# Front of the expert routing moved into the steps of the second feed-forward stage, and its router product with x stationary

**Profiler page.** The page is one execution under the profiler, slowest core; times in us unless marked ns, Lnnn a source line. Parts: engine busy times, 40 slices in busy tenths (PEclk is TensorE's granted clock), DMA queues, the critical chain, the costliest instruction groups (busy, mean ns, idle before and its releaser), DMA issues. The chain is left out here.

```text
span 1389.4 us, 34803 instructions
## 1 busy us (share of the span) xinstructions
PE 1266.2 (91%) x10236; PEld 1076.5 (77%) x10236; DVE 967.1 (70%) x4100; ACT 765.4 (55%) x1805; POOL 764.8 (55%) x1010
## 2 busy tenths in 40 slices
PE   7899999998686689999869999999999876999998
PEld 5667777777645578888759999998988765888887
DVE  6678888878676445655548777888888764555554
ACT  2388888884382234444337666776676542444443
POOL 2288888884424445555325556565686534245443
PEclk9999999998787899999979999999999998999999
DMA  5199970000021112221122122121221012112221
GB/s 146 43 274 271 270 223 0 0 3 1 18 97 39 38 30 30 29 31 30 14 49 57 48 51 51 45 52 49 54 62 46 24 44 66 34 30 31 29 31 15
DMA packets 102887, 85.27 MB, mean 61 GB/s; under 512 B 10791, under 2 KB 90505, under 8 KB 102490
## 3 DMA queue, kind: packets, MB, share of 16 engines
q1 hardware_dynamic: 84084, 65.51, 17.2%
q0 software_dynamic: 17280, 16.17, 6.8%
q10 hardware_dynamic: 1382, 1.83, 0.5%
HBM read 20.92 MB, written 45.78 MB: 48 GB/s over the span
## 5 line engine op out<-in xcount | busy, mean ns | idle before, releaser
L1973 POOL TENSOR_TENSOR attn_z<-attn_top,attn_z 128x256 f32<-128x256 f32 x256 | 154.2, 613 | 35.2 <-DVE attn_top L1923 34.6
L1923 DVE CUSTOM_DVE_ANT_0 attn_z<-banks,rel_bias 128x128 f32<-128x128 f32 (+1 forms) x512 | 147.3, 353 | 23.3 <-PE banks L2056 18.0
L2492 POOL TENSOR_TENSOR ret_rotated<-ret_twins 128x512 f32<-128x512 f32 x64 | 82.1, 1282 | 133.0 <-DVE ret_twins L2402 132.9
L2006 ACT ACTIVATE attn_prob<-banks 128x384 f32<-128x384 f32 x256 | 111.6, 488 | 20.8 <-PE banks L2066 14.4
L997 DVE SCALAR_TENSOR_TENSOR moe_block_act<-banks,moe_block_weights,moe_block_gated 128x128 f32<-128x128 f32 x276 | 77.7, 344 | 64.5 <-ACT moe_block_gated L1052 37.3
L1542 DVE SCALAR_TENSOR_TENSOR moe_block_act<-banks,moe_block_weights,moe_block_gated 128x128 f32<-128x128 f32 x276 | 77.7, 344 | 62.9 <-ACT moe_block_gated L1636 38.2
L2555 ACT ACTIVATE ret_normed<-banks,ret_head_shift,ret_head_rstd 128x128 f32<-128x128 f32 x256 | 96.3, 458 | 45.6 <-DVE ret_head_shift L2426 45.2
L2066 PE MATMUL banks<-ident,attn_z 128*128 128x128 f32 x768 | 111.2, 280 | 0.7
L2066 PEld LDWEIGHTS banks<-ident,attn_z 128*128 128x128 f32 x768 | 82.2, 140 | 20.8 <-issue 14.2
L2587 PE MATMUL banks<-ret_x_hi,ret_hi 128*128 128x256 f32 x256 | 84.8, 331 | 1.9 <-ACT ret_gate L2548 1.0
L1589 POOL DMA_INDIRECT out<-moe_block_y,moe_taken x37 | 58.5, 1580 | 46.5 <-ACT moe_block_y L1646 34.4
(11 more groups left out here) (359 smaller groups left out, 4090.0 us busy)
## 6 DMA issues: line engine op xcount, KB each, us to landing
slots<-moe_pad SPq DMA_DIRECT2D x12, 2560.0 KB, 23.5
ret_twins<-ret_twins SPq DMA_DIRECT2D x256, 64.0 KB
moe_stage<-in_moe_w SPq DMA_DIRECT2D x4, 576.0 KB, 5.8
bias_reversed<-scratch SPq DMA_DIRECT2D x1, 2048.0 KB, 10.2
y_rows<-moe_pad SPq DMA_DIRECT2D x1, 2048.0 KB, 9.3
back_of_seq<-y_rows SPq DMA_DIRECT2D x16, 128.0 KB, 2.3
out<-x_res SPq DMA_DIRECT2D x8, 256.0 KB
ret_stage<-in_ret_w SPq DMA_DIRECT2D x16, 96.0 KB, 2.0
```

The costliest lines, as they stand in the source:

```text
L1923: last = dve.tensor_tensor_reduce(out=z[:, s, cols], in0=ps_s[:, i, cols], in1=bias, scale=1.0, scalar=-3.0e38, op0=ALU.add, op1=ALU.max, ...
L1973: pool.tensor_tensor(z[:, s, P:WIDTH], top[:, s, 1:2].to_broadcast([P, WIDTH - P]), z[:, s, P:WIDTH], ALU.subtract).then_inc(shifted1, 1)
L2006: act.activation(prob[:, slot(k, i), :], ps_p[:, i % 2, 0:WIDTH], ACT.Exp, scale=-1.0).then_inc(prob_ready, 1)
L2492: pool.tensor_tensor(rotated[:, k % 2], twins[:, k % 2, 0], twins[:, k % 2, 1], ALU.add).then_inc(rotated_ready, 1)
```

**Old kernel.**

| | before |
|---|---|
| time, median of 3 | 1389.11 us |
| profiled execution: its own time / its span | 1391.2 us / 1389.4 us |
| PE busy | 1266.2 us (91%) |
| DVE busy | 967.1 us (70%) |
| ACT busy | 765.4 us (55%) |
| POOL busy | 764.8 us (55%) |
| mean granted TensorE clock | 0.96 |

**Task.**

```python
x = x + 0.5 * ffn(layernorm(x))         # base product + low-rank experts, softmax over 8 gates
x = x + attention(layernorm(x))         # 16 heads of 8, relative bias, causal
x = x + 0.5 * ffn(layernorm(x))         # the second feed-forward stage
x = x + 0.5 * moe(layernorm(x))         # the stage whose routing is changed
x = x + retention(layernorm(x))
x = x + 0.5 * moe(layernorm(x))

def moe(h):
    scores = sigmoid(h @ router_w.T)    # 16 experts in 4 groups
    # the best 2 groups, in them the best 4 experts; their scores normalised, times 2.5
    # each token: sum of its 4 experts' silu(h gate) * (h up) down, weighted,
    # plus two shared experts that see every token
```

**Change tried.** The front of the routing becomes a class of its own (RouteHead), whose pieces are called in the steps of ffn2, with three steps more for the last groups. The router product takes x as the stationary operand and the router's 16 columns as the moving one, so the logits come out by token and are copied to SBUF once. One PSUM bank takes the transposes and one the logits, where the front before had two of each. The splits of the experts' weights move from steps 4 to 7 to steps 0 to 3. The loads of the retention's weights, and the splits behind them, go to moe_blocks. To make room, tensors of attention and of the routing share one arena.

```diff
         def beside(engine, which):
-            return [(1, in_last_iteration(engine, GROUPS // U, split[2], split[which]))] if split else []
+            return [(1, in_first_iteration(engine, GROUPS // U, split[2], split[which]))] if split else []
...
+class RouteHead:
...
+        ps_t, ps_logit = banks[:, 6, :], banks[:, 7, 0:GROUP * MOE_E]
...
+        def vector(dve):
+            def shift_of(g, _):
...
+                dve.wait_ge(rstd_done, g + 1)
+                dve.scalar_tensor_tensor(shift[:, at], mv[:, at, 0], -1.0, rstd[:, at], ALU.mult, ALU.mult).then_inc(shift_done, 1)
+            def layernorm(g, _):
+                dve.wait_ge(after_ffn, g + 1)
...     # 4 bn_stats, wait, 4 bn_aggr, as before
+            def split_x(g, _):
+                dve.wait_ge(x_hi_ready, g + 1)
+                dve.tensor_tensor(x_lo[:, g, :], ps_t, x_hi[:, g, :].bitcast(F32), ALU.subtract).then_inc(x_split, 1)
+            return Steps(dve, GROUPS, 1, [(-1, shift_of), (0, layernorm), (-2, split_x)])
...
+            return Steps(pool, GROUPS, 1, [(0, set_tokens), (0, inverse_std)])
...
+            return Steps(act, GROUPS, 1, [(-2, copy_x_hi), (-1, normalise), (-3, copy_logits)])
...
+            def router(g, _):
...
+                for j in range(GROUP):
+                    hi, lo = (part[:, g, j * P:(j + 1) * P] for part in (x_hi, x_lo))
+                    out = ps_logit[:, j * MOE_E:(j + 1) * MOE_E]
+                    pe.matmul(out, hi, r_hi, start=True, stop=False)
+                    pe.matmul(out, hi, r_lo, start=False, stop=False)
+                    last = pe.matmul(out, lo, r_hi, start=False, stop=True)
+                last.then_inc(routed, 1)
+            return Steps(pe, GROUPS, 1, [(-2, transpose_x), (-3, router)])
...
     # moe_route
-            def router(g):
...
-                pe.matmul(out, r_hi, x_hi[:, g, :], start=True, stop=False)
-                pe.matmul(out, r_hi, x_lo[:, g, :], start=False, stop=False)
-                pe.matmul(out, r_lo, x_hi[:, g, :], start=False, stop=True).then_inc(routed, 1)
-            def transpose_logits(g):
...
             def sigmoid(s):
-                act.wait_ge(logits_transposed, (s + 1) * SEG // GROUP)
-                act.activation(exp_l[:, :, :], ps_logit(s), ACT.Exp, scale=-1.0).then_inc(score_ready, 1)
+                act.activation(exp_l[:, :, :], logits[:, s * SEG:(s + 1) * SEG, :], ACT.Exp, scale=-1.0).then_inc(score_ready, 1)
...
     # moe_blocks
         def _(sync):
+            background(sync)
...
-                if s % 2 == 0 and s // 2 < split[2]:
-                    split[1](pool, s // 2)
+                if s % 2 == 0 and 1 <= s // 2 <= split[2]:
+                    split[1](pool, s // 2 - 1)
...
     # front_phase
-LOOPS = 6
+LOOPS, HEAD_STEPS = 6, GROUPS + 3
...
         def _(dve):
-            for n in range(GROUPS):
+            route = head.vector(dve)
+            for n in range(HEAD_STEPS):
+                route.at(n, 0, 1)
                 ffn2.at(n)
+                route.at(n, 1)
         def _(pool):
-            for n in range(-2, GROUPS):
+            route = head.gpsimd(pool)
+            for n in range(-2, HEAD_STEPS):
                 ffn2.at(n)
+                route.at(n)
         def _(pe):
-            for n in range(GROUPS):
-                ffn2.at(n)
+            route = head.tensor(pe)
+            for n in range(HEAD_STEPS):
+                ffn2.at(n, 0, 1)
+                route.at(n, 0, 1)
+                ffn2.at(n, 1, 3)
+                route.at(n, 1)
+                ffn2.at(n, 3)
         def _(act):
-            for n in range(-1, GROUPS):
+            route = head.scalar(act)
+            for n in range(-1, HEAD_STEPS):
                 ffn2.at(n)
+                route.at(n)
```

More of the change, by code:

```diff
@@ L403, with __init__, take @@
               "coef": [1, 4, EDGES], "base": [1, 4, BASE], "region": [P, CLASSES]}
+class Arena:
+    def __init__(self, tensor):
+        self.tensor, self.at = tensor, 0
+    def take(self, shape, dt=F32):
+        size = 1
+        for n in shape[1:]:
+            size *= n
+        part = self.tensor[0:shape[0], self.at:self.at + size]
+        self.at += size
+        if dt != F32:
+            part = part.bitcast(dt)
+        if len(shape) == 3:
+            return part.rearrange("p (a b) -> p a b", a=shape[1])
+        if len(shape) == 4:
+            return part.rearrange("p (a b c) -> p a b c", a=shape[1], b=shape[2])
+        if len(shape) == 5:
+            return part.rearrange("p (a b c d) -> p a b c d", a=shape[1], b=shape[2], c=shape[3])
+        return part
+ARENA, PLACES = 18432, 1640
 class Places:
     INDEX_AT, OPS = 12, 23
-    def __init__(self, nc, ctx, used, tag, w):
+    def __init__(self, nc, arena, used, tag, w):
         def sb(name, shape, dt=F32):
-            return ctx.enter_context(nc.sbuf_tensor(f"{tag}_{name}", shape, dt))
+            return arena.take(shape, dt)
         I32 = mybir.dt.int32
@@ L477, in run, with __init__, sb, sem @@
             ops[i]().then_inc(self.placed, 1)
[L480 to L488, removed]
+class RouteHead:
+    def __init__(self, nc, ctx, tag, used, banks, x_res, ident, neg_half, w, route, after_attention, after_ffn, router_ready):
+        def sb(name, shape, dt=F32):
+            return ctx.enter_context(nc.sbuf_tensor(f"{tag}_{name}", shape, dt))
+        def sem(name):
+            return new_sem(nc, used, f"{tag}_{name}")
+        I32 = mybir.dt.int32
+        rows, x_hi, x_lo, logits = route.rows, route.x_hi, route.x_lo, route.logits
+        stats = sb("stats", [P, TILES, 6])
+        mv = sb("mv", [P, TILES, 2])
+        var_eps = sb("var_eps", [P, TILES])
+        rstd = sb("rstd", [P, TILES])
+        shift = sb("shift", [P, TILES])
+        ps_t, ps_logit = banks[:, 6, :], banks[:, 7, 0:GROUP * MOE_E]
+        stats_done, aggr_done, eps_added, rstd_done = sem("stats_done"), sem("aggr_done"), sem("eps_added"), sem("rstd_done")
+        shift_done, xn_ready, xn_transposed = sem("shift_done"), sem("xn_ready"), sem("xn_transposed")
+        x_hi_ready, x_split, routed, logits_ready = sem("x_hi_ready"), sem("x_split"), sem("routed"), sem("logits_ready")
+        def wait_free(engine, semaphore, value):
+            if value > 0:
+                engine.wait_ge(semaphore, value)
+        def vector(dve):
+            def shift_of(g, _):
+                at = slice(g * GROUP, (g + 1) * GROUP)
+                dve.wait_ge(rstd_done, g + 1)
+                dve.scalar_tensor_tensor(shift[:, at], mv[:, at, 0], -1.0, rstd[:, at], ALU.mult, ALU.mult).then_inc(shift_done, 1)
+            def layernorm(g, _):
+                dve.wait_ge(after_ffn, g + 1)
+                dve.nop(nofuse=True)
+                for j in range(g * GROUP, (g + 1) * GROUP):
+                    last = dve.bn_stats(stats[:, j, :], x_res[:, j, :])
+                last.then_inc(stats_done, 1)
+                dve.wait_ge(stats_done, g + 1)
+                dve.nop(nofuse=True)
+                for j in range(g * GROUP, (g + 1) * GROUP):
+                    last = dve.bn_aggr(mv[:, j, :], stats[:, j, :])
+                last.then_inc(aggr_done, 1)
+            def split_x(g, _):
+                dve.wait_ge(x_hi_ready, g + 1)
+                dve.tensor_tensor(x_lo[:, g, :], ps_t, x_hi[:, g, :].bitcast(F32), ALU.subtract).then_inc(x_split, 1)
+            return Steps(dve, GROUPS, 1, [(-1, shift_of), (0, layernorm), (-2, split_x)])
+        def gpsimd(pool):
+            def set_tokens(g, _):
+                if g == 0:
+                    pool.wait_ge(after_attention, BATCHES)
+                    pool.iota(rows[:, :, ROW_TOKEN:ROW_TOKEN + 1].bitcast(I32), [[P, TILES], [0, 1]], base=0, channel_multiplier=1)
+                    pool.memset(rows[:, :, ROW_TOKEN + 1:], 0.0)
+            def inverse_std(g, _):
+                at = slice(g * GROUP, (g + 1) * GROUP)
+                pool.wait_ge(aggr_done, g + 1)
+                pool.nop(nofuse=True)
+                pool.tensor_scalar(var_eps[:, at], mv[:, at, 1], LN_EPS, None, ALU.add).then_inc(eps_added, 1)
+                pool.wait_ge(eps_added, g + 1)
+                pool.tensor_tensor(rstd[:, at], var_eps[:, at], neg_half[:, 0:GROUP], ALU.pow).then_inc(rstd_done, 1)
+            return Steps(pool, GROUPS, 1, [(0, set_tokens), (0, inverse_std)])
+        def scalar(act):
+            def copy_x_hi(g, _):
+                act.wait_ge(xn_transposed, g + 1)
+                act.copy(x_hi[:, g, :], ps_t).then_inc(x_hi_ready, 1)
+            def normalise(g, _):
+                act.wait_ge(shift_done, g + 1)
+                for j in range(g * GROUP, (g + 1) * GROUP):
+                    last = act.activation(rows[:, j, 0:C], x_res[:, j, :], ACT.Identity, bias=shift[:, j:j + 1], scale=rstd[:, j:j + 1])
+                last.then_inc(xn_ready, 1)
+            def copy_logits(g, _):
+                act.wait_ge(routed, g + 1)
```

(86 more changed lines are left out.)

55 lines of the change are left out of this document (8 added, 47 removed).

**Effect.** New time over old: 1.0044, so close to no change.

The kernel after takes 1396.85 us (median of 12 runs, 1393.38 to 1400.78), the kernel before in the same series 1390.49 us. The ratio is 1.0044, with a 95% interval from 1.0031 to 1.0057: slower by about 6 us. The profiled execution of after took 1399.01 us, with a span of 1397.2 us.

What follows compares the result with a forecast made beforehand. VectorE was taken to bound the second feed-forward stage's steady steps. The terms -14.3 + 13.5 + 6 - 8 - 2 + 1.5 gave -3.3 us, with +0.5 for the retention's loads; 1386.0 us was likeliest, from 1377 to 1396.

Steps and rivals of the forecast that it cites:

- The shortened stage: From the last residual to the first exponential: 26.8 us removed, 10.5 of front and 2.0 of block change left, gaining 14.3.
- VectorE's own added work: In the second feed-forward stage's steps: statistics, short operations and split add 1.9 us a group, 13.5 for seven groups.
- The wait for the shift: In the loop's steps: each shift waits for GpSimd's power of 1.04 us, about 0.9 a step, 6 us in all.
- strongest way to a slower kernel: In steps 0 to 3 each shift waits behind a whole GpSimd weight split, 2.6 us more in each: about 1396 us.
- VectorE's idle time in the last four steps: Between residuals in the last four steps of before: about 8 us idle, which the new work can fill.
- A gain of 2 us for idle TensorE time and a shorter router chain: In the routing's front moved into the loop: idle TensorE time and the shorter router chain take 2 us off the sum.
- The splits' hold on VectorE: In steps 0 to 3: GpSimd's weight splits hold up to four VectorE operations, two before; 1 to 2 us added.
- The retention's loads beside the first gathers: At the routed blocks' first gathers: the retention's weight loads now meet them, adding 0.5 us.

**Why the prediction was wrong.**

The prediction was 1386.0 us, from 1377 to 1396, with faster as the likeliest outcome (a chance of 0.41); the kernel took 1396.85 us, a ratio of 1.0044 (1.0031 to 1.0057) to the kernel before.

**Main cause.** The routing's front left a stage where it took 27.5 us and went into a loop that VectorE already filled, and there it brought waits of its own. From the last residual addition to the first exponential of the scores the kernel after takes 13.4 us, 14.2 less than before, but the last residual addition itself, counted from attention's last one, comes 18.4 us later. The largest single part of these 18.4 us that one of the edits tried took away is a wait: VectorE asks for the shift of the layer norm right at the start of the next step, and GpSimd's power, which it needs, stands in GpSimd's order behind a 2.6 us split of the experts' weights. VectorE stood still for 13.1 us in this way, 9.6 of them in three steps. With only this one VectorE operation of 0.16 us moved behind the feed-forward work of its step, the kernel took 1389.67 us, a ratio of 0.9993 (0.9975 to 1.0011), so the slowdown is gone; with the splits left out it took 1388.68 us (0.9991). Both are only level with before: taking the wait away doesn't bring out the gain that the shorter stage promised.

The wait isn't the only cause. With two of the three products of the router left out, and the waits as they were, the kernel took 1390.66 us (1.0008, 0.9986 to 1.0030), also level with before. From attention's last residual to the first exponential before takes 67.5 us and after 71.7; the later shift makes it 67.5, no splits 66.2, and the shortened router product 66.2. Either cause, taken away, is worth what the kernel lost.

In the prediction's own terms the loop was to grow by 13.5 + 6 - 8 - 2 + 1.5 = 11.0 us. It grew by 18.4. The waits for the shift up to the last residual were 12.1 us in place of 6, which is 6.1 of the 7.4 us that are missing. The other terms came to 6.3 us in place of 5.0; they are near in sum, but not one by one.

**Point by point.**

- *The shortened stage.* The prediction took 26.8 us off from the end of the last residual, left 12.5, and so gained 14.3. Measured: 14.2. Right.
- *VectorE's own added work, 1.9 us a group, 13.5 in all.* About right: in the step of group 2 the statistics, their aggregation and the split of x run from 363.18 to 365.24 us.
- *The wait for the shift, 6 us.* This is the step that failed. It counted 0.9 us a step, the power alone, and that price held where no split stood ahead (0.97 us). The real waits were 4.05, 2.70 and 2.83 us in the steps with a split and about 1 us in most others, 13.1 us in all. The prediction had the mechanism as its strongest way to a slower kernel, with 1396 us as its time, and held it less likely than an average of 0.9 us. That 1396 is so near to the measured time is in part luck: it stood for about 2.6 us more in each of four steps, 10.4 in all, and the waits were longer than 0.9 us by 3.2, 1.8 and 1.9 us in three, 6.9 in all. The program order of GpSimd in the diff already decided it: in each step the split is emitted ahead of the routing's power.
- *VectorE's idle time in the last four steps, 8 us that the new work could fill.* Half of it. Before, VectorE was idle for 8.8 of these 20.2 us, 6.9 of them in two waits for TensorE. After, it is idle for 7.3 of 22.6 us, 2.5 of them for the shift, so some 4 us were filled. That the steps grew by only 2.4 us is also due to the splits, which had held VectorE up there for 4.3 us and were now gone. What was left was not free room, since TensorE was now busy for all 22.6 us. Without the splits, where no long wait for the shift was left, the four steps took even 25.0 us, with TensorE as full and a granted clock of 0.66 in place of 0.75.
- *A gain of 2 us for idle TensorE time and a shorter router chain.* Wrong. The router product with x stationary is twelve matmuls of 16 columns a group; from 336 to 409 us the 96 of them are recorded with 29.7 us in all (they overlap). Before, the 24 matmuls of 512 columns were recorded with 11.0 us, and the transposes of the logits with 3.5. Two thirds of the new product left out gave 5 us by the ratios (1.0044 to 1.0008). In the profiled execution 3.5 us of gain lie behind the last residual, where the last two groups' products follow one another on the way to the exponential, and 1.7 in the last four steps.
- *The splits' hold on VectorE, 1 to 2 us more.* In after only one operation was held up (3.44 us in place of 1.1) where before had two, so the holds themselves became 2 us less: the cost took the form of waits instead. In the kernel before, with nothing but the splits moved to the early steps, they held up four operations. From attention's last residual to the exponential that cost 1.5 us, as the prediction had it, too little for the time to show (1.0019, 0.9995 to 1.0042).
- *The retention's loads beside the first gathers, 0.5 us.* The stretch from the first gather to the first down product grew from 11.0 to 12.3 us, and with the loads held back it was 11.0 again: 1.4 us in place of 0.5. That version was not faster as a whole, however (ratio 1.0085), so the cause is shown for the stretch alone.

**Moving the wait is not removing it.** With the splits put back into their old steps, beside the routing's power, the kernel took 1397.12 us: the three steps between the residual additions of groups 0 and 3 gained 5.7 us, and the four later ones lost 6.4. With the shift asked for later, GpSimd's split no longer made VectorE wait but ran beside operations that it held up: 2.43 us for the shift in place of 0.15. So of 13.1 us of waits 4.2 us came back between attention's last residual and the exponential (67.5 us in place of 71.7); the rest of the 7 us in the times isn't accounted for. It lies in stretches that the edit doesn't touch and that differ between single executions, and whether the edit has a part in it stays open. From the first down product to the end the eight profiled executions took 883.6 to 891.7 us. A saving of both, the later shift and a cheaper router product, wasn't tried.

**What to carry to other kernels.**

Before work is moved into a loop, find what fills that loop, and for every value that the bounding engine will ask another engine for, read what stands ahead of it in that engine's program order, not only how long its maker takes: here VectorE waited up to 4 us for 1.3 us of work. Idle time of the bounding engine in a loop's last steps is not free room before it is known whose work it waits for. And where single profiles differ by some us in parts that an edit doesn't touch, compare stretch by stretch between marks that both kernels have.

**What the runs showed of the hardware.**

While GpSimd runs its 2.6 us subtraction (two SBUF inputs, one SBUF output), some VectorE operations are held until it ends and others don't notice it. Held up: the normalisation (tensor_scalar in fp32, SBUF to SBUF) with 2.42 to 3.45 us for four in place of 1.1, the shift (two SBUF inputs, 4 columns) with 2.43 in place of 0.15, and, in the kernel before, a subtraction of 32 columns with two SBUF inputs with 2.22 in place of 0.19. Not held up, under the same splits: batch-norm statistics (0.87 us for four, with or without), their aggregation (0.38) and the subtraction with an input in PSUM (0.69). The profile counts the held time as busy, so it stands in no list of waits.

The Trainium skill says, in "SBUF — State Buffer", section "Who interferes with whom", that the two engines share one pair of SBUF ports as an exclusive lock, and that VectorE contends in a two-port mode or with two SBUF inputs. The three held operations fit that rule, and this case's traces agree: the section names tensor_scalar among those that can enter a two-port mode, which is the normalisation, and the shift and the subtraction have two SBUF inputs. The shift ended at 352.65 us and its split at 352.63, the subtraction at 365.85 and its split at 365.80. The batch-norm operations the page doesn't name.

In the product with x stationary each matmul has 16 columns to move behind a weight load of 128 columns. In the group that ran from 404.8 to 407.2 us the twelve started 0.21 us apart, with a granted clock of 0.50 (the level of 1.2 GHz) from 398 to 408 us, and a weight load was recorded with 0.33 us. The granted clock was 0.72 from 343 to 373 us, with TensorE busy for 19.7 of 30 us, and in the drain from 398 to 408 us it was at its lower level throughout, although TensorE was busy for 9.2 of these 10 us.
